# Strassen-like seven-product layers: partial sums kept running in PSUM, ScalarE copies on the way, another order of products

**Trace summary.** One profiled execution on the slowest core, in us unless ns is written; L12 is line 12 of the kernel. 1 busy time (PEld: TensorE's weight loads), 2 busy tenths in 40 slices (PEclk: granted clock), 3 DMA queues, 4 the chain that ended last, 5 costly groups with the idle time before them and its releaser, 6 DMA issues.

```text
span 1516.2 us, 26961 instructions
## 1 busy us (share of the span) xinstructions
PE 1503.8 (99%) x10372; PEld 1488.4 (98%) x10372; DVE 869.3 (57%) x1420; ACT 602.5 (40%) x906; POOL 147.5 (10%) x156
## 2 busy tenths in 40 slices
PE   9999999999999999999999999999999999999998
PEld 9998999999999999999999999999999999999998
DVE  8664569964533345455555645555654346435896
ACT  6322345542222335353444535354544222224442
POOL 1321010000100100000010100000000133001210
PEclk9999999999999999999999999999999999999999
DMA  4412212453522469788787979888867758221441
GB/s 140 138 43 68 70 44 84 123 151 129 147 84 70 151 178 220 217 185 233 202 245 186 242 211 205 255 199 249 214 199 197 189 143 213 85 83 44 119 129 58
DMA packets 173461, 232.70 MB, mean 153 GB/s; under 512 B 122346, under 2 KB 123654, under 8 KB 173346
## 3 DMA queue, kind: packets, MB, share of 16 engines
q1 hardware_dynamic: 152540, 184.70, 44.6%
q0 software_dynamic: 17568, 37.60, 9.3%
q10 hardware_dynamic: 3238, 8.78, 1.6%
HBM read 185.28 MB, written 18.95 MB: 135 GB/s over the span
## 4 chain that ended last, share of the span: by engine, by line
PE 92%; DVE 5%; issue 1%; DMA 1%; ACT 1%; DVEq 0%; POOL 0%; SPq 0%; ACTq 0%; POOLq 0%
PE acc L1899 87%; PE acc L1879 2%; DVE w_lo L1352 1%; DMA raw<-stream_dram 1%; DVE yrow L1117 1%; DVE yrow L1116 1%; DVE work L1411 0%; PE acc L2205 0%; PE acc L2291 0%; PE acc L1890 0%; PE acc L1864 0%; PE acc L2058 0%; PE acc L1957 0%; PE acc L2231 0%; DVE acc L1398 0%
## 5 line engine op out<-in xcount | busy, mean ns | idle before, releaser
L1899 PE MATMUL acc<-act_x,w_hi 128*128 128x312 f32 (+8 forms) x2304 | 507.0, 309 | 0.6 <-DVE act_b L1365 0.6
L1899 PE MATMUL acc<-act_b,w_hi 128*128 128x312 f32 (+8 forms) x2048 | 450.1, 309 | 0.8 <-DVE work L1411 0.6
L1899 PE MATMUL acc<-act_a,w_hi 128*128 128x314 f32 (+1 forms) x1920 | 422.0, 309 | 1.7 <-issue 1.2
L1899 PEld LDWEIGHTS acc<-act_x,w_hi 128*128 128x128 f32 x2304 | 385.8, 188 | 1.0 <-ACT act_a L919 1.0
L1301 DVE TENSOR_TENSOR w_lo<-raw,w_hi 128x1024 fp32r<-128x1024 f32 x253 | 308.9, 1221 | 105.5 <-ACT w_hi L566 104.4
L1899 PE MATMUL acc<-act_x,w_lo 128*128 128x312 f32 (+8 forms) x1152 | 355.9, 309 | 0.0
L1899 PEld LDWEIGHTS acc<-act_b,w_hi 128*128 128x128 f32 x2048 | 342.4, 189 | 1.6 <-ACT w_hi L891 0.9
L1899 PEld LDWEIGHTS acc<-act_a,w_hi 128*128 128x128 f32 x1920 | 319.8, 190 | 3.0 <-issue 2.6
L1899 PE MATMUL acc<-act_b,w_lo 128*128 128x314 f32 (+8 forms) x1024 | 315.8, 308 | 0.0
L1899 PE MATMUL acc<-act_a,w_lo 128*128 128x314 f32 (+1 forms) x960 | 294.9, 307 | 0.0
L566 ACT ACTIVATE w_hi<-raw 128x1024 fp32r<-128x1024 f32 x264 | 276.9, 1050 | 10.1 <-DMA rows<-yrow 5.6
(11 more groups left out here) (232 smaller groups left out, 1146.1 us busy)
## 6 DMA issues: line engine op xcount, KB each, us to landing
raw<-stream_dram SPq DMA_DIRECT2D x296, 512.0 KB, 4.1
y_dram<-gath POOLq DMA_DIRECT2D x16, 512.0 KB, 4.3
y_dram<-gath POOLq DMA_DIRECT2D x8, 352.0 KB, 6.1
rows<-x_dram ACTq DMA_DIRECT2D x1, 2500.0 KB
x_dram<-rows ACTq DMA_DIRECT2D x5, 500.0 KB
h_rows_dram<-rows ACTq DMA_DIRECT2D x1, 2500.0 KB
rows<-x_dram POOLq DMA_DIRECT2D x8, 312.5 KB, 8.6
rows<-x_dram SPq DMA_DIRECT2D x5, 448.0 KB
```

What stands on the lines that cost most here:

```text
L1899: ins = pe.matmul(o, w, xs_[h], start=(first and w is hi and xs_ is x_hi), stop=(last and w is lo))
```

**Timings so far.**

- time, median of 3 (lowest to highest): 1518.08 us (1517.46 to 1518.40)
- span of the profiled execution, whose own time was not taken apart from it: 1516.2 us
- TensorE (PE) busy: 1503.8 us, 99%
- VectorE (DVE) busy: 869.3 us, 57%
- ScalarE (ACT) busy: 602.5 us, 40%
- granted TensorE clock, mean: 0.999 of full speed
- first seven-product stage: from about 224.8 to 321 us of the span
- second seven-product stage: from about 1406.8 to 1511 us of the span

**Computes.**

```python
h = x @ lin0_w + lin0_b
h = silu(h @ swi1_w1 + swi1_b1) * (h @ swi1_w2 + swi1_b2)
h = moe(h, gate_w, exp_w1, exp_w3, exp_w2, sh_w1, sh_w3, sh_w2)
h = h @ lin1_w + lin1_b
h = silu(h @ swi2_w1 + swi2_b1) * (h @ swi2_w2 + swi2_b2)
```

**Modification.** Product 1 and product 2 now run on in the PSUM bank of product 0, and from the second column on product 5 as well (and product 6 in the bank of product 3), so that the bank holds the running sum. Between them ScalarE copies the partial sums out (`save_part`), which takes over the first three additions of VectorE in each column. The order of the products from the second column on is 0, 3, 1, 4, 2, 6, 5, in the first column 0, 4, 6, 1, 3, 2, 5. C21 is then complete in the bank without an addition, save in the first column. The programs of ScalarE and VectorE are put in an order to match, and the end of the kernel turns the last tiles in another order.

The old lines that stand in the listing above are left out.

```diff
-        QUAD_BANK = (0, 1, 3, 2, 0, 3, 2)
-        FIRST_ORDER = (0, 4, 6, 1, 2, 3, 5)
-        FIRST_BANK = (0, 1, 3, 2, 4, 3, 5)
+        ORDER = (0, 3, 1, 4, 2, 6, 5)
+        FIRST_ORDER = (0, 4, 6, 1, 3, 2, 5)
+        FIRST_BANK = (0, 0, 0, 2, 4, 3, 5)
         RAW_QUADS = (0, 4, 5)
         POOL_QUADS = (0, 4, 6)
-        DVE_QUADS = (1, 2, 3, 5)
+        DVE_QUADS = (1, 3, 2, 5)
+        BLOCKS = ("C11", "C22", "C12", "C21")
...
+        u3, p7 = [gath[:, 2 * HW + (4 + n) * HT:2 * HW + (5 + n) * HT] for n in range(2)]
+        c22, p_u = [work[:, n * HT:(n + 1) * HT] for n in range(2)]
...
+        def chain_bank(q):
+            return q % 2
+        def block_bank(q, c):
+            if q == 0:
+                return {"C11": 4, "C12": 5, "C21": 3}[c]
+            return {"C11": 3, "C12": 2, "C21": chain_bank(q)}[c]
+        def saved_until(q, name):
+            order = ("p1", "u2", "p7", "u3") if q == 0 else ("p1", "p7", "u2", "u3")
+            return 4 * q + order.index(name) + 1
+        def added_until(q, c):
+            return BLOCKS.index(c) + 1 if q == 0 else 3 * q + 2 + BLOCKS.index(c)
+        def blocks_read(q, c):
+            return 4 * (q // 2) + BLOCKS.index(c) + 1
...
-                    act.wait_ge(s_sum, L.quad_sums + 4 * q + {"S1": 3, "S3": 3, "S2": 3 if q else 4, "S4": 4}[QUADS[t]])
+                    act.wait_ge(s_sum, L.quad_sums + 4 * q + {"S1": 3, "S3": 2, "S2": 3 if q else 4, "S4": 4}[QUADS[t]])
...
+            def gate_block(L, q, c):
+                p = q // 2
+                m = p if c in ("C11", "C12") else p + HK
+                if c == "C21" and q:
+                    act.wait_ge(quad_done, L.quads + quads_until(q, 5))
+                else:
+                    act.wait_ge(c_done, L.c + added_until(q, c))
+                if p >= 1:
+                    act.wait_ge(L.gated.prod, blocks_read(q - 1, c))
+                act.activation(silu4[:, BLOCK[c]], block_source(q, c), ACT.Silu,
                                bias=bias[:, L.b_gate, m:m + 1]).then_inc(L.gated.silu, 1)
-            def quads(L, after_first, after_highs, after_all):
+            def save_part(L, q, name):
+                to, t, last_reader = {"p1": (p1, 0, "C11"), "p7": (p7[:, 0:HL], 3, "C22"),
+                                      "u2": (u2, 1, "C12"), "u3": (u3, 2, "C21" if q == 1 else "C22")}[name]
+                bank = 2 if name == "p7" else chain_bank(q)
+                act.wait_ge(quad_done, L.quads + quads_until(q, t))
+                if q >= 1:
+                    act.wait_ge(c_done, L.c + added_until(q - 1, last_reader))
+                act.activation(to, acc[:, bank, 0:to.shape[-1]], ACT.Copy).then_inc(part_saved, 1)
+            def quads(L, pair_out, near_rows, far_rows, ending):
                 for q in range(KC):
                     p, w = divmod(q, 2)
                     is_gate = w == 0
...
+                    def high(i):
+                        if q + 1 < KC:
+                            quad_high(L, q + 1, ORDER[i])
+                    def gate(c):
+                        if is_gate:
+                            gate_block(L, q, c)
+                    if q == 0:
+                        save_part(L, q, "p1")
+                        high(0)
+                        high(1)
+                        save_part(L, q, "u2")
+                        high(2)
+                        save_part(L, q, "p7")
+                        gate("C11")
+                        high(3)
+                        save_part(L, q, "u3")
+                        high(4)
+                        gate("C22")
+                        high(5)
+                        gate("C12")
+                        high(6)
+                        gate("C21")
+                        continue
+                    high(0)
+                    save_part(L, q, "p1")
+                    high(1)
                     if is_gate:
...
+                        pair_out(p - 1, 0)
+                    save_part(L, q, "p7")
+                    high(2)
                     if is_gate:
...
+                        pair_out(p - 1, 1)
+                    elif p >= 1:
+                        far_rows(p - 1)
+                    save_part(L, q, "u2")
+                    high(3)
+                    if is_gate:
+                        near_rows(p - 1)
+                    high(4)
+                    save_part(L, q, "u3")
+                    gate("C11")
+                    high(5)
+                    gate("C22")
+                    high(6)
+                    gate("C12")
+                    gate("C21")
+                ending()
...
-            def sums_first(L, q, between=None):
+            def sums_first(L, q):
                 L.loaded(dve, q)
                 if q >= 1:
-                    dve.wait_ge(dve_quad_lo, L.dve_lows + lows_until(q - 1, DVE_QUADS[-1] if q == 1 else NQ - 1))
+                    dve.wait_ge(dve_quad_lo, L.dve_lows + lows_until(q - 1, 2))
                 w = 2 * (q % 2)
                 a11, a21, a22 = raw[:, w, 0:HW], raw[:, w + 1, 0:HW], raw[:, w + 1, HW:D]
                 dve.tensor_tensor(S_TMP["S1"], a21, a22, ALU.add).then_inc(s_sum, 1)
                 dve.tensor_tensor(S_TMP["S3"], a11, a21, ALU.subtract).then_inc(s_sum, 1)
-                if between is not None:
-                    between()
+            def sum_second(L, q):
                 dve.wait_ge(s_sum, L.quad_sums + 4 * q + 1)
-                dve.tensor_tensor(S_TMP["S2"], S_TMP["S1"], a11, ALU.subtract).then_inc(s_sum, 1)
+                dve.tensor_tensor(S_TMP["S2"], S_TMP["S1"], raw[:, 2 * (q % 2), 0:HW], ALU.subtract).then_inc(s_sum, 1)
...
+            def add_block(L, q, c):
+                if c == "C22":
+                    dve.wait_ge(part_saved, L.saved + saved_until(q, "u3"))
+                    if q % 2 == 1:
+                        dve.wait_ge(L.gated.silu, blocks_read(q - 1, "C22"))
+                    dve.tensor_tensor(c22[:, 0:HL], p7[:, 0:HL], u3[:, 0:HL], ALU.add).then_inc(c_done, 1)
+                    return
+                t, part, name = {"C11": (4, p1, "p1"), "C12": (6, u2, "u2"), "C21": (5, u3, "u3")}[c]
+                dve.wait_ge(quad_done, L.quads + quads_until(q, t))
+                dve.wait_ge(part_saved, L.saved + saved_until(q, name))
+                n = BLOCK[c].stop - BLOCK[c].start
+                o = acc[:, block_bank(q, c), 0:n]
+                dve.tensor_tensor(o, o, part[:, 0:n], ALU.add).then_inc(c_done, 1)
+            def up_block(L, q, c, freed):
+                p = q // 2
+                m = p if c in ("C11", "C12") else p + HK
+                if c == "C21":
+                    dve.wait_ge(quad_done, L.quads + quads_until(q, 5))
+                else:
+                    dve.wait_ge(c_done, L.c + added_until(q, c))
+                dve.wait_ge(L.gated.silu, blocks_read(q - 1, c))
+                if p >= 1:
+                    dve.wait_ge(freed, 2 * p - (c == "C11"))
+                n = BLOCK[c].stop - BLOCK[c].start
+                source = c22[:, 0:n] if c == "C22" else acc[:, block_bank(q, c), 0:n]
+                dve.scalar_tensor_tensor(out=pw[:, BLOCK[c]], in0=source, scalar=bias[:, L.b_up, m:m + 1],
+                                         in1=silu4[:, BLOCK[c]], op0=ALU.add, op1=ALU.mult
+                                         ).then_inc(L.gated.prod, 1)
+            def quad_sums(L, freed, take_out, after_block):
                 for q in range(KC):
                     p, w = divmod(q, 2)
                     is_gate = w == 0
                     more = q + 1 < KC
...
+                    def low(i):
+                        if more:
+                            quad_low(L, q + 1, ORDER[i])
+                    def block(c):
+                        add_block(L, q, c)
+                        if not is_gate:
+                            up_block(L, q, c, freed)
+                        if not more:
+                            after_block(c)
+                    if more:
                         sums_first(L, q + 1)
...
                     if q == 0:
...
+                        block("C11")
+                        sum_second(L, 1)
+                        low(0)
+                        low(1)
+                        dve.wait_ge(part_saved, L.saved + saved_until(0, "p7"))
+                        link(dve.tensor_tensor(p_u[:, 0:HL], acc[:, 2, 0:HL], u2[:, 0:HL], ALU.add))
+                        low(2)
+                        sum_last(L, 1)
+                        block("C22")
+                        low(3)
+                        dve.wait_ge(quad_done, L.quads + quads_until(0, 6))
+                        o = acc[:, block_bank(0, "C12"), 0:HL]
+                        dve.tensor_tensor(o, o, p_u[:, 0:HL], ALU.add).then_inc(c_done, 1)
+                        low(4)
+                        low(5)
+                        block("C21")
+                        low(6)
+                        continue
+                    if more:
```

(137 more changed lines are left out.)

111 lines of the change are left out of this document (18 added, 93 removed).

**Outcome.** About level: a run takes 0.34% more time than it did.

The changed kernel takes 1524.14 us (median of seven runs, 1522.28 to 1524.63), the kernel before 1518.40 us beside it (seven runs, 1517.46 to 1520.77): 0.34% slower, ratio 1.0034 with a 95% interval of 1.0024 to 1.0044. The profiled execution took 1524.38 us; its span is 1522.8 us, 6.6 us more than before.

What follows compares the result with a forecast made beforehand. The prediction took TensorE to bound the two seven-product stages. It summed 1518.1 + 2.8 (first stage) + 3.5 (second stage) - 0.3 (end) = 1524.1 us and predicted 1524 us, between 1520.5 and 1527.5.

Steps and rivals of the forecast that it cites:

- TensorE bounds the stages; a product stays at 1.74 us: Both seven-product stages: TensorE never idles between 262 and 322 us, twelve matmuls stay at 1.74 us; only waits can change.
- Product 1 of the first column waits for the copy of product 0: First stage, first column: ScalarE reaches that copy only at about 232.0, so product 1 starts near 232.5 instead of 230.03.
- Product 2 then waits for the copy behind the S1 split: First column: the copy behind product 1 ends at about 236.9, so the product that ended at 235.8 ends at 238.7.
- The first stage in all 2.8 us: First stage: the first column's late copies, with small waits in the second column, lose about 2.8 us.
- In the second stage the copy in the second column stands behind the split that waits for a load: Second stage, second column: copy ends near 1427.7, product 1 was due about 1423.1; 4.6 us, net about 3.5 us lost.
- 0.3 us gained at the end: Kernel end: last block's addition of 0.50 us goes, two row additions come ahead of the last one; 0.3 us gained.
- The strongest way to the other side: Both stages: no copy is late, only 2 us of waits and the tail are gained, 1515.5 us; chance of faster 0.07.

**Why the prediction was right in direction and size, and where a step missed.**

The main cause of the slower kernel: the change makes TensorE's next product in a bank wait until ScalarE has copied the sum out of it, or until a block's last reader is done, and in the first three columns of each stage these come late, because they stand in the in-order programs of ScalarE and VectorE behind weight splits that wait for VectorE's sums or for a load. In the first column of each stage TensorE waited 2.4 us and then ran two products at half clock, 1.6 us longer; in the second column of the second stage it waited another 1.54 us. The first three columns lost 2.70 us in the first stage and 3.43 in the second, 6.1 of 6.6 us of the profiled span. With the same copies and the same products, but the copies put ahead of the waiting splits in three columns and one bank wait loosened, the first three columns took 38.73 and 40.18 us, where they had taken 38.27 and 40.11 before the change and 40.97 and 43.54 with it, and the whole kernel was 0.13% slower than before (0.03 to 0.22%) instead of 0.34%. Of the 3.36 us that come back in the second stage, about 1.5 belong to a load that landed earlier in that profiled execution, and not to the order.

Point by point:

- *TensorE bounds the stages; a product stays at 1.74 us, so the change can only remove waits or add them.* The first half is right. The second missed: the matmuls are as many, but TensorE was busy 2.9 us longer, as products 1 and 3 of each stage's first column took 5.06 and 5.07 us, at half clock, instead of 3.5. The columns from the fourth on take nearly what they took before (0.26 and 0.38 us more per stage, mostly 0.2 us in every second column, where the copy ahead of product 2 comes a little late). The prediction had nothing for that.
- *Product 1 of the first column waits for the copy of product 0, which ScalarE reaches only behind the linear layer's last splits; about 2.5 us.* Right: 2.39 and 2.38 us in the two stages. The Trainium skill says the rule behind it, on the page "PSUM — Partial Sum Buffer", section "Engine vs sequencer instructions": ScalarE, VectorE and GpSimd work off their queues strictly in order. The trace agrees: the product to be copied had long ended when ScalarE, from 228.98 to 231.72 us, was still at its earlier splits, and with the copy moved up in its program this wait was gone.
- *Product 2 then waits for the copy behind the S1 split (ScalarE's high part of S1, which waits for VectorE's sum), so that the first column loses 2.9 us.* This step missed. There was no such wait in the changed kernel. What took its place was TensorE's clock: after the 2.39 us the granted clock fell from 2.4 to 1.2 GHz, products 1 and 3 took 5.06 us instead of 3.5, and the copy came in time for the slowed engine. The copy itself was as late as forecast (it ended at 236.52 us, forecast about 236.9): with the wait filled by matmuls the clock did not fall and product 2 waited 0.8 us for it, with the copy of product 0 moved up it waited 2.89 us. The size of the step came out near, 3.4 us to the second column's start against 2.9, because the engine lost by its clock what it would otherwise have lost by this wait. That is luck in part: the forecast had no term for the clock.
- *The first stage in all 2.8 us.* 2.70 to the fourth column, 2.96 to the next layer. Here too the nearness is partly luck: the first column lost 3.36 us instead of 2.9, and the second and third took 24.69 us together instead of 25.35. With the first column back at 12.72 us the third took 13.16 us again (13.15 before the change), so these 0.66 us were no gain of the new order.
- *In the second stage the copy in the second column stands behind the split that waits for a load; 4.6 us there, of which 1.1 had been lost before as well: 3.5 us.* Right in mechanism and near in size: product 1 waited 1.54 us for that copy, on top of the 3.4 us that the first column had already lost, so that it came about 5 us late, and the stretch lost 3.43 us. With only this column's copies moved up, it lost 1.55, some 0.5 us of the difference because the clock did not fall in the first column of that execution.
- *0.3 us gained at the end.* 0.22 us (5.25 to 5.03 us behind the last product).
- *The strongest way to the other side, that no copy would be late, 1515.5 us* (1518.1 less 2 us of waits and 0.3 us at the end is 1515.8). It did not happen with this order, and the runs show how far it is: with the late copies of three columns moved up the kernel still took 1.0013 times the time of before. VectorE's and ScalarE's chain then still holds TensorE for 0.3 and 0.4 us in the second and third column of the first stage, and for 0.3 and 1.1 us in the second.

That the waits stand one behind another is shown by the sequence of runs. Moving up the first copy alone brought nothing (1524.50 us, product 2 waited 2.89 us instead); moving up those of two columns brought the first column back to 12.73 us, and 1.86 us of waiting for the first column's C12 appeared in the second (1522.78 us); loosening that wait left 0.3 us of it and bared 1.06 us in the third (1521.27 us); moving up that column's copies removed them (1519.85 us). VectorE's amount of work did not bound these columns in the changed kernel: in the second column of the first stage it was busy 11.31 of 12.33 us there, and 12.06 of 12.20 in the kernel before, which was faster.

What stays open is whether the rest, 1.2 us by the medians, would go with a still better order, and how much of the second stage's loss would come back in executions in which the load lands late: with the copies of two columns moved up and the bank wait loosened, ScalarE waited 1.91 us for it, and the stretch was still 1.6 us longer than before the change.

**What to carry to other kernels.**

Letting TensorE run on in a PSUM bank saves additions, but turns every copy of a partial sum into something that TensorE can wait for; before doing it, look for the place that the copy has in the copying engine's program, and for what the instructions ahead of it wait for, above all in the first rounds, where inputs have just come. When such a wait is removed, look for the next late copy to take its place (here 2.39 us gave way to 2.89), and read the gain at a later boundary (here the fourth column), not at the wait itself.

**What the runs showed of the hardware.**

TensorE's clock fell after quite short idle times, and not every time. In the changed kernel it fell after the waits of 2.39 and 2.38 us (granted clock 0.50 behind each). With ScalarE's copies in other orders it fell in the first stage after waits of 1.86, 2.39 and 2.89 us, but not in the second stage of the same executions after 1.90, 2.38 and 2.89 us. It did not fall after the waits of 1.54 to 1.64 us. Where it fell, the next two products took 5.0 to 5.1 us instead of 3.5, some 1.5 us more.

The Trainium skill, on the page "TensorE: Matmul & The Clock Gate", "Part 1: The HAM clock gate", has the two levels and says that one and the same kernel can show different numbers of slow matmuls from run to run. The trace agrees: at one place, the first column of the second stage, a wait of 2.38 us had slow matmuls (1.2 GHz) behind it in the changed kernel, and none in the run in which only the second column's copies had been moved up.
